# Raw contexts turned once and kept turned in HBM for the second cross-attention layer; the first layer scales them behind the turn

**Profiler page.** The page is one execution under the profiler, slowest core; times in us unless marked ns, Lnnn a source line. Parts: engine busy times, 40 slices in busy tenths (PEclk is TensorE's granted clock), DMA queues, the critical chain, the costliest instruction groups (busy, mean ns, idle before and its releaser), DMA issues.

```text
span 1779.9 us, 56474 instructions
## 1 busy us (share of the span) xinstructions
PE 1675.8 (94%) x20868; PEld 1339.9 (75%) x20868; DVE 1311.5 (74%) x2973; ACT 1148.8 (65%) x1533; POOL 641.9 (36%) x618
## 2 busy tenths in 40 slices
PE   4788869999999999999999999999999999999997
PEld 4544548888888888888777778788888888877775
DVE  3567558888888888888876667677777777777774
ACT  2256556666666667766666766666766666676665
POOL 1367645554445555555443221111111111111221
PEclk9899989999999999999999999999999999999999
DMA  3000036666656666655545556666666666656641
GB/s 95 1 1 0 1 89 147 136 142 138 139 139 141 142 142 142 142 138 136 129 117 126 111 109 141 144 140 139 139 136 137 136 136 137 138 125 133 144 88 39
DMA packets 92277, 207.25 MB, mean 116 GB/s; under 512 B 53548, under 2 KB 59468, under 8 KB 92172
## 3 DMA queue, kind: packets, MB, share of 16 engines
q1 hardware_dynamic: 90204, 204.85, 51.6%
q10 hardware_dynamic: 1968, 0.96, 0.3%
HBM read 51.83 MB, written 0.92 MB: 30 GB/s over the span
## 4 chain that ended last, share of the span: by engine, by line
PE 74%; issue 4%; ACT 3%; SPq 2%; POOL 1%; DVE 1%; DMA 1%; POOLq 0%; DVEq 0%; ACTq 0%
PE ps L1189 19%; PE ps L1165 17%; PE ps L1205 16%; PE ps L1177 9%; PE ps L1146 8%; PE ps L1132 4%; ACT c_probs L1084 2%; SPq L976 1%; SPq L988 1%; ACT c_v_op L1114 1%; DMA c_k_op<-c_k_hi 0%; DVE c_k_lo L1042 0%; DVE c_part_max L1051 0%; DVE c_y L1330 0%; PE ps L1235 0%
## 5 line engine op out<-in xcount | busy, mean ns | idle before, releaser
L1051 DVE TENSOR_REDUCE c_part_max<-ps 128x1 f32<-128x500 f32 x1344 | 832.0, 671 | 262.7 <-PE ps L1165 254.8
L1084 ACT ACTIVATE c_probs<-ps 125x896 f32<-125x896 f32 x768 | 702.1, 917 | 222.4 <-PE ps L1189 142.5
L1189 PEld LDWEIGHTS ps<-c_q_op,c_k_op 103*125 103x125 f32 x3072 | 424.8, 188 | 153.7 <-issue 63.2
L1189 PE MATMUL ps<-c_q_op,c_k_op 103*125 103x224 f32 x3072 | 485.0, 287 | 19.0 <-issue 7.9
L1165 PE MATMUL ps<-c_k_hi,c_q_blk 128*128 128x500 f32 x1344 | 497.8, 441 | 4.0 <-DVE c_part_max L1051 1.7
L1008 POOL TENSOR_TENSOR c_q_op<-c_q_parts,quad_mask 96x224 fp32r<-96x224 f32 x256 | 135.5, 559 | 727.5 <-DMA c_q_parts<-oT_all 488.5
L1205 PE MATMUL ps<-c_probs,c_v_op 125*32 125x168 f32 (+1 forms) x12288 | 324.8, 261 | 0.0
L1205 PEld LDWEIGHTS ps<-c_probs,c_v_op 125*32 125x32 f32 x12288 | 283.9, 110 | 44.0 <-ACT c_probs L1084 13.3
L1165 PEld LDWEIGHTS ps<-c_k_hi,c_q_blk 128*128 128x128 f32 x1344 | 223.9, 190 | 72.1 <-DVE c_part_max L1051 45.6
L1146 PE MATMUL ps<-c_ctxT,wk 128*128 128x500 f32 x384 | 196.8, 596 | 3.5 <-ACT c_ctxT L1091 3.5
L1177 PE MATMUL ps<-wv,c_ctxT 128*125 128x128 f32 x1536 | 194.7, 276 | 0.9
(11 more groups left out here) (144 smaller groups left out, 1364.6 us busy)
## 6 DMA issues: line engine op xcount, KB each, us to landing
c_k_op<-c_k_hi SPq DMA_DIRECT2D x512, 187.5 KB, 5.4
c_raw<-in_ctx_dram SPq DMA_DIRECT2D x64, 750.0 KB
c_k_op<-c_k_lo SPq DMA_DIRECT2D x256, 187.5 KB, 5.7
c_q_parts<-q_hi SPq DMA_DIRECT2D x512, 7.0 KB
c_q_parts<-oT_all SPq DMA_DIRECT2D x256, 7.0 KB
x_all<-in_x_dram SPq DMA_DIRECT2D x1, 896.0 KB, 6.8
out_dram<-c_xhat SPq DMA_DIRECT2D x7, 112.0 KB, 2.1
w<-in_L_xattn_ff_w_dram ACTq DMA_DIRECT2D x1, 256.0 KB, 7.1
```

The source lines that it names most:

```text
L1051: nc.vector.tensor_reduce(part_max[:, i // 3, i % 3:i % 3 + 1], ps[:, 4 + i % 3, 0:JB], AX.X, ALU.max).then_inc(m["max_done"], 1)
L1084: nc.scalar.activation(probs[(NT * u + n) % NB][:, :].rearrange("p (a n) -> p a n", a=2), ps[0:JP, 2 * k:2 * k + 2, 0:2 * GT], ACT.Exp).th ...
L1189: mm = nc.tensor.matmul(ps[0:JP, 2 * k + g // 2, GT * (g % 2):GT * (g % 2) + GT], k_op[u][:, g, JP * n:JP * n + JP], q_op[u][:, g, :, :].r ...
```

**Starting point.**

| what | value |
|---|---|
| median of 3 runs | 1782.43 us (1781.22 to 1786.95) |
| profiled execution, its own time | 1781.99 us |
| its span, granted TensorE clock | 1779.9 us, 0.986 of full |
| PE / DVE / ACT / POOL busy, us | 1675.8 / 1311.5 / 1148.8 / 641.9 |
| chain of waits that ended last | 74% PE, 4% issue, 3% ACT, 2% SyncE's queue |
| DMA queue q1 | 204.85 MB, 51.6% of 16 engines' span |
| copies `c_k_op<-c_k_hi` | x512, 187.5 KB each, 5.4 us to landing |
| start of the cross-attention | about 231.6 us |

**Computes.**

```python
# layer 0
xs = _layernorm(src, ln2_g, ln2_b)
kv = xs @ ed_wkv
k2, v2 = (_heads(t) for t in jnp.split(kv, 2, axis=-1))
q2 = _heads(xq @ ed_wq)
wei2 = jax.nn.softmax(jnp.einsum('bhtd,bhjd->bhtj', q2, k2) * scale, axis=-1)
ed_out = _merge(jnp.einsum('bhtj,bhjd->bhtd', wei2, v2)) @ ed_wproj + ed_bproj
# layer 1
k_ = (k @ Wk + bk).reshape(b, lv, N_HEAD, qh)      # k = v = the same context, raw
v_ = (v @ Wv + bv).reshape(b, lv, N_HEAD, vh)
scores = jnp.einsum('bqhd,bkhd->bhqk', q_, k_) / np.sqrt(qh)
out = jnp.einsum('bhqk,bkhd->bqhd', softmax(scores), v_)
```

**Change tried.** In layer 0 the raw rows are turned as they are. The weights `wk0` and `wv0` have the mean over their input channels subtracted in the setup, which takes the place of subtracting the mean of a row. The reciprocal deviations (125 x 12) go to HBM and come back as one row of 1500 spread over 128 partitions; GpSimd multiplies `ctxT` by them into a new buffer `normal`, in two parts, from which keys and values are projected. `ctxT` (raw, turned) is also written to HBM. In layer 1 that copy is loaded, alternately into `ctxT` and `normal`, and there are no transposes and no reads of them by ScalarE. In layer 0 the transposes move ahead by six weighted sums and the variances to the end of the step before.

```diff
+    "deviations": nc.dram_tensor("deviations", [B, JP, NT], F32, kind="Internal").ap(),
+    "turned": nc.dram_tensor("turned_contexts", [B, C, J], F32, kind="Internal").ap()}
@@ setup, TensorE then VectorE
+            pe.wait_ge(folded, 8)
+            nc.tensor.matmul(ps[:, 1, 0:C], mean[:, :], s["wk0"][:, :], start=True, stop=True)
+            nc.tensor.matmul(ps[:, 2, 0:C], mean[:, :], s["wv0"][:, :], start=True, stop=True).then_inc(m["means"], 1)
+            dve.wait_ge(m["means"], 1)
+            for bank, name in ((1, "wk0"), (2, "wv0")):
+                nc.vector.tensor_tensor(s[name][:, :], s[name][:, :], ps[:, bank, 0:C], ALU.subtract
+                                        ).then_inc(folded, 1)
@@ slot_names
-             (7, True), (8, True), ("average", here), ("context0", ahead), (9, True), ("projection", here), (10, True),
-             (11, True), ("context1", ahead)]
+             (7, True), (8, True), ("context0", turned), ("average", here), ("context1", turned), (9, True),
+             ("projection", here), (10, True), (11, True)]
@@ cross_attention
-    xhat = [sb(f"xhat{u}", [JP, NT, C]) for u in range(2)]
+    normal, spread = sb("normal", [C, J]), sb("spread", [C, J])
+    contexts = (ctxT, normal)
+    def load_turned(sp, q, u):
+        wait_alone(sp, m["gates"], m["v_projected"], 2 * (q - 1))
+        if isinstance(q, int) and q == B:
+            sp.wait_ge(m["normed"], 2 * B)
+            sp.wait_ge(m["spilled"], 16 * B)
+        sp.dma_start(contexts[u][:, :].unsqueeze(1), c0["turned"][bass.ds(q - B, 1), :, :].rearrange("b c j -> c b j")
+                     ).then_inc(m[f"loaded{u}"], 16)
+    def write_deviations(sp, q, u):
+        wait_alone(sp, m["gates"], m["rstd_done"], q + 1)
+        sp.dma_start(c0["deviations"][bass.ds(q, 1), :, :].rearrange("b p n -> p b n"), rstd[u][:, :].unsqueeze(1)
+                     ).then_inc(m["rstd_written"], 16)
+    def spread_deviations(sp, q):
+        wait_alone(sp, m["gates"], m["rstd_written"], 16 * (max(q, 1) + 1 if isinstance(q, int) else q + 1))
+        if not (isinstance(q, int) and q == 0):
+            wait_alone(sp, m["gates"], m["normed"], 2 * q)
+        sp.dma_start(spread[:, :], c0["deviations"].rearrange("b p n -> b (p n)")[bass.ds(q, 1), :].to_broadcast([C, J])
+                     ).then_inc(m["spread"], 16)
+    def spill(sp, q, index):
+        wait_alone(sp, m["gates"], m["slot_read"], index + 1)
+        sp.dma_start(c0["turned"][bass.ds(q, 1), :, :].rearrange("b c j -> c b j"), ctxT[:, :].unsqueeze(1)
+                     ).then_inc(m["spilled"], 16)
@@ copy_keys
         for part, src in enumerate((k_hi, k_lo, k_hi)):
+            if part == 1 and layer_of(q + 1, layer) == 0 and not first:
+                spread_deviations(sp, q + 1)
@@ normalise (GpSimd)
-        nc.gpsimd.tensor_tensor(xhat[u][:, :, :], raw[u][:, :, :],
-                                mv[u][:, :, 0:1].to_broadcast([JP, NT, C]), ALU.subtract
-        nc.gpsimd.tensor_tensor(xhat[u][:, :, :], xhat[u][:, :, :],
-                                rstd[u][:, :].unsqueeze(2).to_broadcast([JP, NT, C]), ALU.mult
+        pool.wait_ge(m["spread"], 16 * (q + 1))
+        pool.wait_ge(m["slot_read"], index + 1)
+        if not (isinstance(q, int) and q == 0):
+            pool.wait_ge(m["v_projected"], 2 * (q - 1) + part + 1)
+        n0, n1 = (0, 8) if part == 0 else (8, NT)
+        nc.gpsimd.tensor_tensor(normal[:, JP * n0:JP * n1].rearrange("c (n p) -> c n p", p=JP),
+                                ctxT[:, JP * n0:JP * n1].rearrange("c (n p) -> c n p", p=JP),
+                                spread[:, :].rearrange("c (p n) -> c n p", n=NT)[:, n0:n1, :], ALU.mult
@@ tensor_step
+        if turned_ahead:
+            transpose_ctx(pe, b + 2, u, 0, at("context0"), False)
         for n in range(0, 6):
             weighted_sum(pe, b, u, n, layer)
         maxima(2)
-        if ahead:
-            transpose_ctx(pe, b + 2, u, 0, at("context0"), False, layer_of(b + 2, layer))
+        if turned_ahead:
+            transpose_ctx(pe, b + 2, u, 1, at("context1"), False)
         maxima(2)
@@ vector_step
         maxima(range(0, 1))
-        if layer_of(b + 2, layer) == 0:
-            variances(dve, b + 2, u)
@@ (its end)
             low_keys(dve, b + 2, 1, False, layer_of(b + 2, layer))
+        if layer_of(b + 3, layer) == 0:
+            variances(dve, b + 3, 1 - u)
@@ gpsimd_step (its start, and behind block_queries)
+        if layer_of(b + 2, layer) == 0:
+            context_deviation(nc, pool, s, ve, rstd[u], b + 2, m)
+        if layer_of(b + 2, layer) == 0:
+            normalise(pool, b + 2, 0, slot(b, "context0", layer)[0])
+            normalise(pool, b + 2, 1, slot(b, "context1", layer)[0])
@@ sync_step
-        if layer == 0 and (not isinstance(b, int) or b + 3 < B + 2):
-            sp.wait_ge(m["normed"], b + 2)
-            load(sp, b + 3, 1 - u, layer_of(b + 3, layer))
+        if layer_of(b + 3, layer) == 0:
+            wait_alone(sp, m["gates"], m["transposed"], 2 * (b + 2))
+            load(sp, b + 3, 1 - u, 0)
+        if layer_of(b + 2, layer) == 0:
+            write_deviations(sp, b + 2, u)
         if kind != "last":
-            copy_keys(sp, b + 1, 1 - u, first, layer)
+            copy_keys(sp, b + 1, 1 - u, False, layer)
         if kind == "full":
             copy_queries(sp, b + 2, u, False, layer_of(b + 2, layer))
-        if layer_of(b + 2, layer) == 1 and (not isinstance(b, int) or b + 4 < END):
-            load_after_transposes(sp, b + 4, u, 1)
+        if layer_of(b + 2, layer) == 0:
+            spill(sp, b + 2, slot(b, "context1", layer)[0])
+        if layer_of(b + 3, layer) == 1 and (not isinstance(b, int) or b + 3 < END):
+            load_turned(sp, b + 3, 1 - u)
```

More of the change, by code:

```diff
@@ L91, in build @@
                   "ve": first.enter_context(nc.sbuf_tensor("c0_ve", [JP, NT], F32)),
-                  "rstd": [first.enter_context(nc.sbuf_tensor(f"c0_rstd{u}", [JP, NT], F32)) for u in range(2)]}
+                  "rstd": [first.enter_context(nc.sbuf_tensor(f"c0_rstd{u}", [JP, NT], F32)) for u in range(2)],
+                  "deviations": nc.dram_tensor("deviations", [B, JP, NT], F32, kind="Internal").ap(),
+                  "turned": nc.dram_tensor("turned_contexts", [B, C, J], F32, kind="Internal").ap()}
             with ExitStack() as own:
@@ L145 @@
                   "u_turned", "u_rden", "u_ao", "u_ao_tr", "u_proj", "u_y", "u_resid", "u_y_tr", "u_qp", "u_q_hi",
-                  "u_q_lo", "u_st", "u_ag", "u_ve", "u_rs", "u_yhat", "u_gained", "u_offset", "u_stored"]
+                  "u_q_lo", "rstd_written", "spread", "spilled", "u_st", "u_ag", "u_ve", "u_rs", "u_yhat", "u_gained", "u_offset", "u_stored"]
 def load_context(nc, sp, ctx, raw, q, loaded):
@@ L163, in context_variances @@
         dve.wait_ge(m["rstd_done"], q)
-    if not (isinstance(q, int) and q < 2):
-        dve.wait_ge(m["normed"], q - 1)
     wait_alone(dve, m["gates"], m["stat"], NT * (q + 1))
@@ L178, in context_deviation @@
                             ).then_inc(m["rstd_done"], 1)
[L181 to L189, removed]
 def setup(nc, s, own, ps, x, ctx, mask, w, c0):
-    m = own.enter_context(semaphores(nc, "su_", ["loaded", "pad_zeroed", "mask_loaded", "consts", "consts_dve", "bias_ready", "folded"]))
+    m = own.enter_context(semaphores(nc, "su_", ["loaded", "pad_zeroed", "mask_loaded", "consts", "consts_dve", "bias_ready", "folded", "means"]))
+    mean = own.enter_context(nc.sbuf_tensor("mean", [C, C], F32))
     loaded, consts, consts_dve = m["loaded"], m["consts"], m["consts_dve"]
@@ L888, in slot_names @@
         return [0, 1, 2, 3, "sums0", 4, 5, 6, 7, "average", 8, 9, "projection", 10, 11]
-    prepare, ahead = kind_of(b) != "last", kind_of(b) == "full"
+    prepare, turned = kind_of(b) != "last", b + 2 < B
     order = [(0, True), (1, True), (2, True), ("rows", after), (3, True), ("sums0", here), (4, True), ("queries", after),
              ("values0", prepare), ("sums1", here and UNIT[w][2] == 2), (5, True), (6, True), ("values1", prepare),
-             (7, True), (8, True), ("average", here), ("context0", ahead), (9, True), ("projection", here), (10, True),
-             (11, True), ("context1", ahead)]
+             (7, True), (8, True), ("context0", turned), ("average", here), ("context1", turned), (9, True),
+             ("projection", here), (10, True), (11, True)]
     return [name for name, used in order if used]
 PROLOGUE_SLOTS = 6
-PLAIN = slot_names(LOOPS[0].start)
+PLAIN = [slot_names(loop.start) for loop in LOOPS]
 FIRST_SLOT = [PROLOGUE_SLOTS]
@@ L909, in slot @@
     start = LOOPS[layer].start
-    k = PLAIN.index(name)
-    return len(PLAIN) * (b - start) + FIRST_SLOT[start] + k, k % 2
+    k = PLAIN[layer].index(name)
+    return len(PLAIN[layer]) * (b - start) + FIRST_SLOT[start] + k, k % 2
 def layer_of(q, layer):
@@ L940, in cross_attention @@
     y_ve, y_rstd = sb("y_ve", [PT, UP]), sb("y_rstd", [PT, UP])
```

(72 more changed lines are left out.)

17 lines of the change are left out of this document (6 added, 11 removed).

**Predicted.** It took TensorE to bound both layers, busy 198.46 of 200 us in layer 1. 47 us gained less 6 for the start less 12 in layer 0 made 29 us off: 1753 us, between 1732 and 1780.

**After the run.** New time over old: 1.0929, so slower.

The changed kernel takes 1949.45 us (1943.82 to 1955.66, four runs) against 1783.62 us for the kernel before on the same chip: 1.0929 times as long, 95% interval 1.089 to 1.0968, slower by 166 us.

The account below looks back on a forecast made before the run.

Parts of the forecast that it names:

- The start: Setup's centring plus the first two items' deviations spread before the first keys: estimated to add 6 us for both.
- The loss in layer 0: SyncE's key copies begin some 3 us later, behind the deviations' write, with the spread among them: 12 us for 30 items.
- The margin: Layer 0: key copies landed at about 624.5 to 626 against high keys due at 625.23, fitting or missing by under 1 us.
- the strongest way to the other side: Layer 0: copies landing 2 us or more late in each of 30 items cost 60 us and more; 1800 us, slower 0.11.
- The gain in layer 1: Removing 384 transposes, 51.5 us of TensorE, 1.6 us an item, was to save 47 us, as VectorE paces runs of maxima.

**Why the prediction was wrong.**

It said 1753 us and faster; measured are 1949.45 us, 9.3% slower.

**The start came out.** Expected were 6 us for the centring and the longer way to the first keys; the first join of the maxima (VectorE's reduction that closes an item's row maxima) came 5.8 us later. In four more kernels with the same spread at the start it came 2.7 to 5.9 us later. What share is the centring was not taken apart, so that the number fits is in part luck.

**The loss in layer 0 was mis-sized, and this decided the outcome.** The prediction saw that the key copies must land before the next high keys, that the write of the deviations stands ahead of them and the spread among them, and priced it at 3 us of delay that just fits: 12 us for 30 items. Layer 0 lost 168.2 us, 28.5 us an item in place of 22.85. The failing step is that it charged the write nothing but the wait for the reciprocal deviation. That wait was near its 3 us, 3.6 us each (25.5 us in 7). But the write must also land before SyncE may issue the spread, and with it the eight key copies behind. In the trace it is issued at 652.29 and the spread at 660.96, with 4.8 us of idle queue. The margin was also read too wide: the prediction took its period of 23.42 us from one gap between raw loads, while the high keys came every 22.87 us, at 624.68 and not 625.23. The path that it named as the strongest way to the other side, key copies landing late in every item, is the one that came: it put that at 2 us or more an item, and it was 5.6.

**The main cause: the raw load runs on few DMA engines, and the small write that SyncE now waits for stands behind it.** While only a raw load of 125 partitions flows, the DMA share is 0.29 to 0.30. Before, the load was issued 6.5 us ahead of the key copies, and nothing waited for a small transfer behind it. In the changed kernel the write's last packet came 7.7 us after its issue, 0.2 us after the last packet of the raw load (medians); where the raw load was split, and also where it was whole but through before the write, it came 1.0 us after its issue. In the changed kernel a late SyncE issues the raw load late, the write waits behind that load, the spread for the write, the keys for the spread, and SyncE is late again: a round of 29.0 us. With the raw load issued as 112 and 13 partitions, byte for byte the same, the kernel took 1856.8 us in place of 1949.5, and an item of layer 0 24.84 us; the wait for the written deviations was gone. This is 92.3 us of layer 0's 168.2. A part of it is clock: TensorE's granted clock was at 1.2 GHz for 143 us of layer 0's 893.6 in the changed kernel, for 24 of 801.3 with the split, and for 3 of 725.4 in the kernel before. What that is worth by itself was not separated. The Trainium skill, page "DMA: Bandwidth & Descriptors", section "Why a DMA increments its semaphore by 16 and not by 1", states that a copy is split over the largest count up to 16 that divides the slowest dimension of both sides, and that for one issued by SyncE these are the lowest-numbered engines; by that rule 125 partitions get 5, 112 get 16 and 13 get 13. The trace agrees on the count: a share of 0.30 of 16 engines for the load of 125, and 0.88 for the split load alone. Which engines they are no run here shows, only that the write waits behind the load.

**The second cause: the round trip through HBM.** With the spread read from data that are there at the outset (so that layer 0 scales by other numbers), and with no write and no wait for it or for the reciprocal deviation, but the raw load unsplit, the kernel took 1890.1 us. With that and the split load it took 1819.9 us, and layer 0 767.0 us. So with the split in place the trip costs 34.3 us, and without the split 58.2 us. This holds the wait for the reciprocal deviation, 4.1 us each with the split (33.1 us in 8). The one other order that was tried on SyncE did not hide the trip: with the spread moved behind all twelve key copies the kernel took 1975.1 us. The write was quick there, but write, twelve copies, spread, scaling, keys and the variances of the next item form a loop of 29.2 us.

**What stays open.** Of layer 0's loss 41.6 us remain without either cause. Some 20 us are 0.93 us in each of 21 settled items. The rest lies at the layer's ends: three of its last items took 30.0 to 31.4 us, and 26.6 before. In the settled items a wait of 0.65 us for the rows of maxima stands before the first scores, which was 0.17 us or less at that place before; the rest was not taken apart.

**The gain in layer 1 was mis-sized.** The prediction kept 47 of the transposes' 51.5 us, since TensorE was busy for 198.46 of 200 us; it saw VectorE's runs of maxima and took 4.5 us off for them. The gain was 7.1 us. TensorE was busy, but the work of an item's end was not bound by it: a run of six maxima of 0.67 us on VectorE, their join, their turn on TensorE (0.27 us), VectorE's rows of maxima (1.08 us), and only then the first scores of the next item. The transposes filled the gaps of this chain. Timelines of one such end, before and then after:

```profile
1314.41 3.74 DVE L1051 TENSOR_REDUCE c_part_max<-ps 128x1 f32<-128x500 f32 x6 [1.39 <-PE ps L1165]
1318.50 0.27 PE L1171 MATMUL ps<-ident,c_negmax 128*7 128x128 f32 x1
1318.61 0.59 PE L1132 MATMUL ps<-ident,c_raw 125*128 125x125 f32 x4
1318.88 1.08 DVE L1066 TENSOR_TENSOR c_q_op<-ps,ident 7x896 fp32r<-7x896 f32 x1 [0.51 <-PE ps L1171]
1320.21 0.69 PE L1189 MATMUL ps<-c_q_op,c_k_op 103*125 103x224 f32 x4 [0.17 <-issue]
```

```profile
1416.67 3.60 DVE L1068 TENSOR_REDUCE c_part_max<-ps 128x1 f32<-128x500 f32 x6 [1.40 <-PE ps L1179]
1417.41 0.49 PE L1179 MATMUL ps<-c_k_hi,c_q_blk 128*128 128x500 f32 x1 [0.32 <-DVE c_part_max L1068]
1420.62 0.27 PE L1185 MATMUL ps<-ident,c_negmax 128*7 128x128 f32 x1
1421.00 1.08 DVE L1083 TENSOR_TENSOR c_q_op<-ps,ident 7x896 fp32r<-7x896 f32 x1 [0.51 <-PE ps L1185]
1422.34 0.69 PE L1204 MATMUL ps<-c_q_op,c_k_op 103*125 103x224 f32 x4 [0.60 <-DVE c_q_op L1083]
```

From the first of the six maxima to the first scores it is 5.80 us before and 5.67 us after, of which the way from the turn on is 1.71 and 1.72 us. So 1.6 us less of TensorE's work made this stretch 0.13 us shorter. Where the transposes stood, TensorE now waits, 0.60 us in place of 0.17, and in the run of maxima 0.32 us. With maxima over half the columns an item of layer 1 fell from 22.70 to 22.03 us, and with the turn ahead of the last scores as well to 21.60 us, with TensorE busy for 198.05 of 200 us. Both edits shorten this chain and leave TensorE's work as it is. What they would give with the transposes in place was not tried.

**What to carry to other kernels.**

Ask of every transfer that something waits for which engines it and the transfers issued ahead of it run on: the mean share over 16 engines, 0.67 here, hides that a load on few of them is what everything queues behind. A small value that has to travel through HBM and back inside a pipeline step is priced from issue to landing with its neighbours in flight, and one wait in an issue queue that runs in order, as SyncE's did here, holds all that stands behind it. An engine that is 99% busy need not bound the kernel: before a piece of its work is priced as gain, follow the chain across that place and see whether the work fills a wait of another chain.

**What the runs showed of the hardware that was not expected.**

- A write of 6 KB from 125 partitions kept its issuer waiting until 8.7 us after its issue with the 125-partition load in flight; with that load split the spread went out 3.4 us after the write, and no wait for it was seen. The write's packets were through 7.7 us after its issue in the one case and 1.0 us in the other.
- The same 768 KB flow at 120 to 123 GB/s from one issue of 125 partitions. In two issues of 112 and 13 the load alone moved at 301 GB/s in a stretch of 1 us.
- GpSimd's product of 1500 columns with the spread read at a stride of 12 took 4.23 us for both parts, though it reads no more than its former contiguous product of 1536 columns, which took 2.76 us. No run changed the stride alone.
- In layer 0 the granted TensorE clock fell to 0.91 of full over 600 to 800 us, a mix of 1.2 and 2.4 GHz, where it was 1.00 before; in the run with the split load, TensorE busy for 188.38 of 200 us, it was 1.00 again. After a wait of 3.17 us two key projections take 2.03 us at a granted clock of 0.50 (1.2 GHz), and 1.01 us in layer 1 at 1.00, without such a wait. The first fence has their row and the stretch with its clock (third number from the end), the second the row of layer 1:

```profile
611.92 2.03 PE L1166 MATMUL ps<-c_normal,wk 128*128 128x500 f32 x2 [3.17 <-POOL c_normal L1042]
611.92:613.95 2.03, 2.03 (x4) 1.03 (x4) 0.00 (x0) 0.00 (x0) 1.31 (x1) 0.50 0.96 180
```

```profile
1419.34 1.01 PE L1166 MATMUL ps<-c_normal,wk 128*128 128x500 f32 x2
```
